# The query loop, the seams between the stages and the gate banks of a fused two-layer kernel rearranged

## The diff under test

- Query loop: the sum of the rotary parts moves from VectorE to GpSimd, directly behind its cosine product; VectorE's sine products read the projection in PSUM instead of its copy in SBUF; the projections cycle through four banks instead of two.
- The statistics of the next group's rows move from behind the query loop into its steps 1 to 6. The diagonal of maxima of head 0 is made inside the loop (at step 12 or 15 of GpSimd's). TensorE computes two units of head 0's scores, and the first rough scores of head 1, in steps 16 and 17.
- End of layer 0: the feed-forward product is ordered by halves of the tokens; the sum, statistics, transposes, the copy of the transposed rows and its bf16 split go by halves.
- Gate blocks: three pairs of banks instead of two, with parts of blocks 1 and 2 issued earlier.
- Seam to the next group: the first half of the next rows is transposed ahead of the last unit of values of the last head, and copied by halves.

```diff
@@ -273,6 +273,10 @@
+def project_bank(i):
+    return (0, 1, 6, 7)[i % 4]
...
@@ -420,16 +432,6 @@
-for i in range(16):
-    u, (q, t) = n * 16 + i, query_step(i)
-    cs = cos[:, TPC * c + t, :].unsqueeze(1).broadcast_to([128, 4, 64])
-    if i >= 2:
-        pool.wait_ge(S["qr_ready"], u - 1)
-    pool.wait_ge(S["qn_ready"], u + 1)
-    nc.gpsimd.tensor_tensor(qr1[:, i % 2], qtok[:, i % 4, :, 64:128], cs, ALU.mult) \
-        .then_inc(S["qc_ready"], 1)
@@ -451,8 +453,12 @@
         .then_inc(S["maxd_ready"], 1)
-    if isinstance(h, int) and h == 0:
-        pool.wait_ge(S["qt_ready"], n * 16 + 16)
+    if not (isinstance(h, int) and h == 0):
+        joined_max(h, par)
+def joined_max(h, par):
+    m = nm[:, :] if c else pm[:, par, 0:TPC]
@@ -478,9 +484,25 @@
-diagonal_max(0, 0)
+for i in range(16):
+    u, (q, t) = n * 16 + i, query_step(i)
+    cs = cos[:, TPC * c + t, :].unsqueeze(1).broadcast_to([128, 4, 64])
+    if i >= 2:
+        pool.wait_ge(S["qr_ready"], u - 1)
+    if i == (15 if c else 12):
+        diagonal_max(0, 0)
+    pool.wait_ge(S["qn_ready"], u + 1)
+    nc.gpsimd.tensor_tensor(qr1[:, i % 2], qtok[:, i % 4, :, 64:128], cs, ALU.mult) \
+        .then_inc(S["qc_ready"], 1)
+    pool.wait_ge(S["qc_ready"], u + 1)
+    pool.wait_ge(S["qrope_parts"], u + 1)
+    nc.gpsimd.tensor_tensor(qtok[:, i % 4, :, 64:128], qr1[:, i % 2], qr2[:, i % 2], ALU.add) \
+        .then_inc(S["qr_ready"], 1)
...
     row_scales(n + 1, 0)
+pool.wait_ge(S["qt_ready"], n * 16 + 16)
+joined_max(0, 0)
@@ -539,9 +561,16 @@
+def copy_turned(i):
+    for g in range(2):
+        act.wait_ge(S["xT_ready"], 2 * i + g + 1)
+        nc.scalar.copy(xnT[:, :, token_half(g)], ps[:, 6 + g, :].rearrange("p (k n) -> p k n", k=KD)) \
+            .then_inc(S["xnT_ready"], 1)
...
 def layer0(n):
-    act.wait_ge(S["xT_ready"], 2 * n + 1)
-    nc.scalar.copy(xnT, ps[:, 6:8, :]).then_inc(S["xnT_ready"], 1)
+    if n == 0:
+        copy_turned(0)
...
@@ -709,6 +737,8 @@
 copy_context(H - 1, 1)
+if n + 1 < B * NC:
+    copy_turned(2 * n + 2)
...
@@ -940,9 +968,20 @@
-row_stats(n, 1, add_feed_forward)
+for g in range(2):
+    add_feed_forward(g)
+    ts = range(2 * g, 2 * g + 2)
+    for t in ts:
+        ins = v.bn_stats(stats[:, t, :], xg[:, c, t, :])
+    linked(ins)
+    for t in ts:
+        ins = v.bn_aggr(mv[:, t, :], stats[:, t, :])
+    linked(ins)
+    s = slice(2 * g, 2 * g + 2)
+    v.tensor_scalar(ve[:, s], mv[:, s, 1], LN_EPS, None, ALU.add).then_inc(S["var_ready"], 1)
+    if g == 0:
+        output(2)
 normalise_rows(n, 1)
-output(2)
@@ -964,10 +1003,12 @@
     last_block_weights()
-dve.wait_ge(S["xnT_ready"], 2 * n + 2)
-linked(v.tensor_copy(XH[:, :, :], xnT))
-v.tensor_tensor(XL[:, :, :], xnT, XH[:, :, :], ALU.subtract) \
-    .then_inc(S["xsplit_ready"], 1)
+for g in range(2):
+    dve.wait_ge(S["xnT_ready"], 4 * n + 3 + g)
+    ts = token_half(g)
+    linked(v.tensor_copy(XH[:, :, ts], xnT[:, :, ts]))
+    v.tensor_tensor(XL[:, :, ts], xnT[:, :, ts], XH[:, :, ts], ALU.subtract) \
+        .then_inc(S["xsplit_ready"], 1)
...
@@ -1053,12 +1094,13 @@
 dve.wait_ge(S["y2_ready"], n + 1)
-linked(v.tensor_tensor(xg[:, c], xg[:, c], token_major_all(6), ALU.add))
+v.tensor_tensor(xg[:, c], xg[:, c], token_major_all(6), ALU.add).then_inc(S["y2_added"], 1)
+dve.wait_ge(S["y2_added"], n + 1)
...
     u, (q, t) = n * 16 + i, query_step(i)
-    src, p = qtok[:, i % 4], i % 2
+    src, p = ps[:, project_bank(i), :].rearrange("p (h c) -> p h c", h=4), i % 2
@@ -1067,13 +1109,6 @@
-def rope_add(i):
-    u, p = n * 16 + i, i % 2
-    dve.wait_ge(S["qc_ready"], u + 1)
-    dve.wait_ge(S["qrope_parts"], u + 1)
-    v.tensor_tensor(qtok[:, i % 4, :, 64:128], qr1[:, p], qr2[:, p], ALU.add) \
-        .then_inc(S["qr_ready"], 1)
@@ -1148,23 +1183,38 @@
-        if first and n + 1 < B * NC and u == 0:
-            dve.wait_ge(x_loaded[(n + 1) % NC], ((n + 1) // NC) * 16 + 16)
-            row_stats(n + 1, 0)
+def next_stats(i):
+    xr = xg[:, (n + 1) % NC]
+    if i == 0:
+        dve.wait_ge(x_loaded[(n + 1) % NC], ((n + 1) // NC) * 16 + 16)
+    if i < TPC:
+        ins = v.bn_stats(stats[:, i, :], xr[:, i, :])
+        if i == TPC - 1:
+            linked(ins)
+    elif i == TPC:
+        for t in range(TPC):
+            ins = v.bn_aggr(mv[:, t, :], stats[:, t, :])
+        linked(ins)
+    else:
+        for g in range(2):
+            s = slice(2 * g, 2 * g + 2)
+            v.tensor_scalar(ve[:, s], mv[:, s, 1], LN_EPS, None, ALU.add).then_inc(S["var_ready"], 1)
...
         rope_sin(i)
-    if 1 <= i <= 16:
-        rope_add(i - 1)
...
         q_low(i - 2)
+    if n + 1 < B * NC and 1 <= i <= 6:
+        next_stats(i - 1)
...
         row_max(0, 0, j)
-if c:
-    join_max(0, 0)
+    if c and i == 15:
+        join_max(0, 0)
@@ -1246,14 +1296,14 @@
-def transposes(i):
-    for g in range(2):
+def transposes(i, halves=(0, 1)):
+    for g in halves:
...
             for t in (2 * g, 2 * g + 1):
-                last = nc.tensor.transpose(ps[:, 6 + k, t * 128:t * 128 + 128],
+                last = nc.tensor.transpose(ps[:, 6 + g, (2 * k + t % 2) * 128:(2 * k + t % 2 + 1) * 128],
                                            xn[:, t, k * 128:k * 128 + 128], ident)
-    last.then_inc(S["xT_ready"], 1)
+        last.then_inc(S["xT_ready"], 1)
...
@@ -1383,77 +1433,83 @@
 pe.wait_ge(S["up_copied"], n * 4 + 4)
-for q in range(4):
-    pe.wait_ge(S["act8_ready"], n * 4 + q + 1)
-    for g in range(2):
+for g in range(2):
+    for q in range(4):
+        if g == 0:
+            if q == 3:
+                output(6)
+            pe.wait_ge(S["act8_ready"], n * 4 + q + 1)
...
             last.then_inc(S["y0_ready"], 1)
-    if q:
-        prep(WQ + q)
-output(6, 7)
-stay_awake(2, 14 if prev is None else 8)
+        if q and g == 0:
+            prep(WQ + q)
+output(7)
+stay_awake(2, 10 if prev is None else 8)
...
 transposes(2 * n + 1)
-pe.wait_ge(S["xnT_ready"], 2 * n + 2)
...
 for t in range(TPC):
+    if t % 2 == 0:
+        pe.wait_ge(S["xnT_ready"], 4 * n + 3 + t // 2)
...
 last.then_inc(S["ra_ready"], 1)
-pe.wait_ge(S["xsplit_ready"], n + 1)
 for t in range(TPC):
+    if t % 2 == 0:
+        pe.wait_ge(S["xsplit_ready"], 2 * n + 1 + t // 2)
...
-def gate_up(m):
+def gate_up(m, sides=(0, 1)):
     m0, w = FM[m]
-    if m >= 2:
-        pe.wait_ge(S["hf_ready"], n * NM + m - 1)
+    if m >= 3 and 0 in sides:
+        pe.wait_ge(S["hf_ready"], n * NM + m - 2)
     if m == NM - 1:
-        split3(ps[:, 2 + 2 * (m % 2), :],
+        split3(ps[:, gate_bank(m), :],
...
         return
-    for g in range(2):
+    for g in sides:
         at = m0 + g * (UP + REST)
-        split3(ps[:, 2 + 2 * (m % 2) + g, :],
+        split3(ps[:, gate_bank(m) + g, :],
...
     if m == NM - 1:
-        split3(ps[:, 2 + 2 * (m % 2), :], [((BRH[:, :], BRL[:, :]), (ZH, ZL))], start=False) \
+        split3(ps[:, gate_bank(m), :], [((BRH[:, :], BRL[:, :]), (ZH, ZL))], start=False) \
...
         r = slice(64 * g, 64 * g + 64)
-        last = split3(ps[0:w, 2 + 2 * (m % 2) + g, :],
+        last = split3(ps[0:w, gate_bank(m) + g, :],
...
     pe.wait_ge(S["out_added"], n * TPC)
+gate_up(1, sides=(0,))
...
 for t in range(TPC):
-    last = nc.tensor.transpose(ps[:, 1, t * 128:t * 128 + 128], xaw[:, t, :], ident)
+    last = nc.tensor.transpose(ps[:, 7, t * 128:t * 128 + 128], xaw[:, t, :], ident)
 last.then_inc(S["xawT_ready"], 1)
-gate_up(1)
+gate_up(1, sides=(1,))
+gate_up(2, sides=(0,))
...
@@ -1512,9 +1575,11 @@
 tok = slice(t * 128, t * 128 + 128)
-if i >= 2:
-    pe.wait_ge(S["qn_ready"], u - 1)
-split3(ps[:, i % 2, :],
+if i == 2:
+    pe.wait_ge(S["y2_added"], n + 1)
+if i >= 4:
+    pe.wait_ge(S["qrope_parts"], u - 3)
+split3(ps[:, project_bank(i), :],
...
@@ -1571,8 +1638,10 @@
 if isinstance(h, int) and h == 0:
-    if u < 2:
-        pe.wait_ge(S["qtl_ready"], n * 16 + 15 + u)
+    if score_bank(c, u) < 4:
+        pe.wait_ge(S["qtl_ready"], n * 16 + 13 + score_bank(c, u))
+    else:
+        pe.wait_ge(S["max_ready"], jn(0, NJ - 1) + 1)
@@ -1632,10 +1701,11 @@
 for u in range(NU):
-    if not last:
+    if not last and not (first and u == 0):
...
             rough_scores(h + 1, j)
-    scores(h, u)
+    if not (first and u in early):
+        scores(h, u)
@@ -1644,9 +1714,15 @@
+early = (2, 3) if c else (1, 2)
...
         project(i)
+    else:
+        scores(0, early[i - 16])
+    if i == 17:
+        for j in units(0):
+            rough_scores(1, j)
@@ -1664,10 +1740,13 @@
 for u in range(NU - LAG, NU):
+    if u == NU - 1 and n + 1 < B * NC:
+        pe.wait_ge(S["cv_ready"], (n + 1) * H - 1)
+        transposes(2 * n + 2, halves=(0,))
...
     pe.wait_ge(S["cv_ready"], (n + 1) * H)
-    transposes(2 * n + 2)
+    transposes(2 * n + 2, halves=(1,))
```

(46 more changed lines are left out.)

## The program it belongs to

```python
def _layernorm(x, axis=-1, eps=1e-05):
    m = jnp.mean(x, axis=axis, keepdims=True)
    v = jnp.var(x, axis=axis, keepdims=True)
    return (x - m) / jnp.sqrt(v + eps)
...
xn = _layernorm(x, axis=-1)
x = x + _L0_attn_ref(xn, ...) + _L0_ffn_ref(xn, ...)   # linear attention with 4 memory banks; fp8 gelu feed-forward
xn = _layernorm(x, axis=-1)
x = x + _L1_attn_ref(xn, ...) + _L1_ffn_ref(xn, ...)   # causal attention, 16 heads; gated feed-forward, experts
...
# _L1_attn_ref
q = (x @ wq).reshape(B, T, H, QKD)                       # 128 values without, 64 with rotary positions
q_rope = x * cos + rotate_half(x) * sin
att = softmax(q @ k.T * scale + causal)
return (att @ v) @ wo
# _L1_ffn_ref
hidden = jax.nn.silu(gate) * up                          # gate and up: 688 columns, with shared and expert additions
return hidden @ W_down + ...
```

## Where the time went without the edit

| | |
|---|---|
| time, median of 3 runs | 1022.85 us (1018.85 to 1028.88) |
| the profiled execution: its time, its span | 1016.82 us, 1014.8 us |
| TensorE (PE) busy | 931.5 us, 92% |
| VectorE (DVE) busy | 809.3 us, 80% |
| ScalarE (ACT) busy | 564.2 us, 56% |
| GpSimd (POOL) busy | 247.9 us, 24% |
| granted TensorE clock | 0.996 of full speed |

### One profiled run, no edit

How to read it: one execution, slowest core, us unless ns; L and a number is a source line. 1 busy time by engine, 2 the same in 40 slices (tenths; PEclk the granted TensorE clock), 3 DMA queues, 4 the chain that set the end, 5 groups by cost and what they waited for, 6 DMA issues and landing times.

```text
span 1014.8 us, 24521 instructions
## 1 busy us (share of the span) xinstructions
PE 931.5 (92%) x9005; PEld 605.8 (60%) x9005; DVE 809.3 (80%) x1694; ACT 564.2 (56%) x1114; POOL 247.9 (24%) x312
## 2 busy tenths in 40 slices
PE   4898998998989989999989899899898998999998
PEld 2464545775646556666656654577564655666666
DVE  4778599886775999999967759988677598999993
ACT  1352355776322567777865125577542256778783
POOL 1421034551010322223210103455101032232221
PEclk9899999999999999999999999999999999999999
DMA  9413000000010000000000100000000000000000
GB/s 332 160 38 108 1 1 1 2 0 1 1 42 1 2 1 2 0 0 0 0 1 1 43 1 1 2 1 1 1 1 22 1 1 2 2 0 0 0 1 22
DMA packets 12580, 20.17 MB, mean 20 GB/s; under 512 B 1708, under 2 KB 10908, under 8 KB 12004
## 3 DMA queue, kind: packets, MB, share of 16 engines
q1 hardware_dynamic: 11716, 17.84, 5.1%
q10 hardware_dynamic: 800, 1.45, 0.4%
HBM read 17.19 MB, written 2.10 MB: 19 GB/s over the span
## 4 chain that ended last, share of the span: by engine, by line
PE 67%; DVE 17%; ACT 6%; issue 6%; POOL 2%; DMA 1%; DVEq 0%; ACTq 0%; POOLq 0%
PE ps L1581 5%; PE ps L1583 5%; PE ps L1582 5%; PE ps L1563 5%; PE ps L1244 5%; PE ps L1600 5%; PE ps L1246 4%; PE ps L1245 4%; PE ps L1618 3%; PE ps L1619 3%; PE ps L1617 3%; PE ps L1324 2%; DVE arena L1068 2%; PE ps L1356 2%; PE ps L1310 2%
## 5 line engine op out<-in xcount | busy, mean ns | idle before, releaser
L673 ACT ACTIVATE arena<-ps 128x512 bf16<-128x512 f32 (+1 forms) x352 | 183.1, 520 | 100.0 <-PE ps L1600 78.4
L1105 DVE TENSOR_REDUCE pm<-ps 128x1 f32<-128x512 f32 (+3 forms) x384 | 206.0, 549 | 25.4 <-PE ps L1563 15.8
L1119 DVE TENSOR_TENSOR arena<-ps,arena 128x512 bf16<-128x512 f32 (+1 forms) x352 | 204.3, 589 | 26.0 <-ACT ps L674 24.4
L674 ACT ACTIVATE ps<-ps 128x512 f32<-128x512 f32 (+1 forms) x352 | 182.4, 518 | 0.0
L1617 PE MATMUL ps<-LAT,arena 128*128 128x65 bf16 x1152 | 141.3, 193 | 2.4 <-DVE arena L1119 2.4
L1618 PE MATMUL ps<-LAT,arena 128*128 128x64 bf16 x1152 | 142.0, 195 | 0.0
L1619 PE MATMUL ps<-LAT,arena 128*128 128x65 bf16 x1152 | 140.4, 191 | 0.0
L1581 PE MATMUL ps<-arena,KTH 128*128 (+4 forms) x384 | 125.0, 325 | 0.3
L1582 PE MATMUL ps<-arena,KTH 128*128 (+4 forms) x384 | 125.0, 326 | 0.0
L1563 PE MATMUL ps<-KTH,arena 128*128 128x512 bf16 (+3 forms) x384 | 117.0, 325 | 7.4 <-DVE pm L1105 7.4
L1583 PE MATMUL ps<-arena,KTL 128*128 (+4 forms) x384 | 123.4, 326 | 0.0
(11 more groups left out here) (256 smaller groups left out, 2132.9 us busy)
## 6 DMA issues: line engine op xcount, KB each, us to landing
xg<-x_dram SPq DMA_DIRECT2D x4, 512.0 KB, 3.9
arena<-wg_dram SPq DMA_DIRECT2D x1, 2048.0 KB, 13.1
arena<-wqT_dram SPq DMA_DIRECT2D x1, 2048.0 KB, 10.7
arena<-wo_dram SPq DMA_DIRECT2D x1, 2048.0 KB, 9.3
out_dram<-xg SPq DMA_DIRECT2D x4, 512.0 KB, 3.0
arena<-wgu_dram SPq DMA_DIRECT2D x1, 1376.0 KB, 13.2
const<-const_dram ACTq DMA_DIRECT2D x1, 1088.0 KB, 11.5
arena<-wl_dram SPq DMA_DIRECT2D x1, 1024.0 KB, 16.3
```

The source lines that it names most:

```text
L673: nc.scalar.activation(PH[:, p, cols], s, ACT.Exp)
L674: nc.scalar.activation(s, s, ACT.Exp).then_inc(S["ph_ready"], 1)
L1105: v.tensor_reduce(pm[:, par, at:at + 1], ps[:, bank, 0:w], AX.X, ALU.max, negate=True) \
L1119: v.tensor_tensor(PL[:, p, cols], ps[:, score_bank(c, u), cols], PH[:, p, cols], ALU.subtract) \
```

## A guess before measuring

TensorE was taken to bound most of the kernel but to wait for others where the change acts. Query loop 4 x 3.5, halves 4 x 2.0 and seam 3 x 1.2 sum to 25.6 us, so 997 us, range 985 to 1013 us.

## Measured

The kernel now needs 3.0% less time.

The changed kernel took 988.16 us (median of 6 runs, 986.06 to 994.30), the kernel before 1020.85 us in the 6 runs beside it. The ratio is 0.9697, with a 95% interval of 0.9661 to 0.9733: 3.0% faster, 32.7 us by the medians. The profiled execution took 994.30 us and spans 992.5 us, the slowest of the six, at a mean granted clock of 0.982. It is 22.5 us faster than the profiled execution of the kernel before, where the medians are 32.7 us apart; the traces so show less of a gain than the times do.

A forecast was written before the change was run, and what follows sets the result against it.

The forecast's parts named there:

- VectorE sets the pace of the query loop, and GpSimd's product holds up its sine product: Query step: VectorE works about as long as the step; its 0.81 us sine product and GpSimd's 0.76 us product hinder each other.
- GpSimd's pair fits into a step: Query loop: GpSimd's product of 0.76 us and the sum, estimated the same, fit in a step of some 2.0 us.
- The query loop and the wait behind it give 3.5 us a group, 14 us in all: Query loop and stretch behind it: of 5.3 us TensorE idle time, 3.5 us come back per group, in four groups.
- Early scores, early maxima and statistics fill the wait behind the loop: Stretch behind the query loop, TensorE idle 1.3 us: work moved into the loop fills it, counted within 3.5 us per group.
- Four banks let TensorE run ahead: Query loop: four projection banks let TensorE run ahead; no size of its own, counted within 3.5 us per group.
- Halves at the end of layer 0 give 2.0 us four times: End of layer 0: one half's statistics, transposes and copies overlap the other's product, returning 2.0 us of 3.2 us idle.
- The seam gives 1.2 us three times: Seam between groups: 1.2 us of TensorE's 3.4 us idle time come back, three times.
- The third pair of gate banks gives nothing: Gate blocks: the third pair of banks counts as nothing, since TensorE is nearly full there.
- the main term: Query loop and the wait behind it: relieving VectorE of the sum and freeing its sine products, 4 x 3.5 us.
- the heads of the attention, counted as nothing: Main loop of the heads: no gain counted, since TensorE is nearly full there.

## Looking back

### Why the prediction was right, and where its terms were off

The forecast was 997 us, 25.6 us less than 1022.85 us, and the kernel took 988.16 us, 32.7 us less than the 1020.85 us measured beside it. The main cause is the relief of VectorE in the query loop: its rotary sum went to GpSimd, and its sine products read PSUM, where GpSimd's products don't hold them up. The loop stretch below is that from the first copied projection of a group to its first exponential, summed over the four groups; c = 0 marks groups 0 and 2, c = 1 groups 1 and 3. With only the rotary sum put back on VectorE and the sine products put back on the SBUF copy, all else left changed, the kernel took 1008.1 us and the loop stretch 146.5 us, against 125.6 us in the changed kernel and 147.4 us before: 20.9 of the loop's 21.8 us. By the ratios to the kernel before, 0.9889 and 0.9697, the two are worth about 20 of some 31 us.

- **VectorE sets the pace of the query loop, and GpSimd's product holds up its sine product: right.** With the sine products alone reading SBUF again, one of them took 0.78 us beside a GpSimd product and 0.28 us alone, and the loops took 6.7 us more. With the sum alone back, they took 10.2 us more. Together they cost more than the two added up (20.9 against 16.9 us); that TensorE's own work covers a part of either is my reading of this, and no run shows it. The Trainium skill (GPSIMD Engine Reference, section 1, Specifications) says that GpSimd's SBUF interfaces are shared with VectorE, with contention where a VectorE instruction has two SBUF inputs; the traces agree, 0.81 us with two SBUF inputs and 0.28 us with one of them in PSUM.
- **GpSimd's pair fits into a step: right.** The sum on GpSimd took 0.73 us, as its product does, 1.5 us in a step of 1.7 to 1.8 us on average.
- **The query loop and the wait behind it give 3.5 us a group, 14 us in all: mis-sized.** They gave 6.3 us in a group with c = 0 and 4.6 us in one with c = 1, 21.8 us in all. The step that failed took the idle time of TensorE, 5.3 us in group 1, as the bound of what can come back, and then two thirds of it. It is no bound. In group 0 TensorE was idle for 4.5 us of the stretch before and the stretch became 6.3 us shorter; these are its windows, before and changed:

```profile
128.30:164.50 36.20, 31.72 (x171) 16.29 (x169) 33.35 (x69) 18.64 (x33) 13.90 (x18) 1.00 0.00 1
143.50:173.40 29.90, 29.68 (x177) 18.10 (x178) 22.23 (x62) 17.37 (x33) 25.66 (x36) 1.00 0.00 1
```

TensorE's busy time fell by 2.0 us, though it had two units of scores more to do there; in group 1 it fell from 32.17 to 30.70 us. A matmul that stands alone shows 0.38 us, in a row they start 0.22 us apart, so broken rows show as busy.
- **Early scores, early maxima and statistics fill the wait behind the loop: right for c = 0, wrong for c = 1.** With the sum, the PSUM operand and the banks alone on the kernel before the loop stretch was already 126.1 us. The early parts took 2.1 us off the way to the last exponential, over all four groups: they saved 2.1 us in each group with c = 0 and lost 1.1 us in each with c = 1. There the maxima's diagonal stands on GpSimd ahead of the last cosine product, and TensorE waits 1.89 us ahead of the last turn, where it waits 1.34 us without the early parts, and then 1.62 us for the diagonal. So the first exponential comes within 0.2 us of the same place, but from the ninth on each comes 1.1 us later: behind the last turn VectorE's low parts and row maxima come late too, and TensorE waits 1.14 us for these. The early parts with the diagonal behind the last product were not tried, so that it is the cause stays a reading of these rows of the changed kernel:

```profile
356.91 1.04 POOL L453 TENSOR_TENSOR maxd<-identb,nm 128x512 bf16<-128x512 bf16 x1 [1.74 <-issue]
357.91 0.72 POOL L495 TENSOR_TENSOR arena<-arena,const 128x256 f32<-128x256 f32 x1
358.71 0.72 POOL L499 TENSOR_TENSOR arena<-arena 128x256 f32<-128x256 f32 x1
...
359.49 0.66 PE L1594 MATMUL ps<-const,arena 128*128 128x128 f32 x4 [1.89 <-POOL arena L499]
...
360.80 0.69 DVE L1116 TENSOR_TENSOR arena<-ps,arena 128x512 bf16<-128x512 f32 x1 [2.83 <-ACT arena L674]
...
362.14 0.39 PE L1630 MATMUL ps<-KTH,arena 128*128 128x512 bf16 x1 [1.14 <-DVE pm L1140]
```

- **Four banks let TensorE run ahead: nearly nothing.** With two banks the loops took 0.9 us more.
- **Halves at the end of layer 0 give 2.0 us four times: about half.** Layer 0 became 1.4 us shorter in each of groups 1 to 3, 4.2 us in all. In group 0 nothing of it shows beside the loss at the start.
- **The seam gives 1.2 us three times: near.** It gave 4.9 us in all, 1.6 us each. No run took the halves, the seam or the gate banks alone; but the stretches of all three agree within 0.1 us in the traces of all six kernels that have these parts, whatever their query loop.
- **The third pair of gate banks gives nothing: wrong.** From the router's tanh to the first copied projection 1.8 us went in each of groups 1 to 3, 5.4 us. The marks inside this stretch show it behind the start of the gate blocks: from the router's tanh to the end of the last gate tanh it took 22.9 us instead of 24.7 us in group 1. The step that failed counted the stretch as nothing because TensorE is nearly full there; it was idle for 2.1 us of 36.0 us, and 1.8 us came back. In group 0, where weights are prepared between the blocks, it gave nothing.
- **Not foreseen: the start of the kernel.** The new order of the feed-forward product left TensorE idle for 2.44 us instead of 1.13 us between pieces of weight preparation in group 0, and the granted clock fell from 1.0 to 0.5. From the first of these pieces to the router's tanh it took 28.8 us, and 20.9 us with the old order in that group alone, with which the kernel took 982.1 us, a ratio of 0.9627 against 0.9697; the two intervals overlap. The rest of the 15.3 us that the changed kernel's profiled execution lost at its start lies ahead of these pieces, where the clock fell at 30 to 50 us. It did so before the change too (0.71 in the window of 30 to 40 us, 0.63 in the changed kernel), and no run shows it to be of the change's doing.

The range held, and the mechanism of the main term too, but that the total came so near is partly luck. By the traces the loop gave 7.8 us more than forecast, the gate banks 5.4 us, the seam 1.3 us and the heads of the attention, counted as nothing, 1.1 us; the halves gave 3.8 us less, and the new order took some 8 us at the start. That adds up to about 30 us, where the times show 31 to 33 us.

### What to carry to other kernels

Where VectorE paces a loop beside GpSimd, look for VectorE operations of two SBUF operands that end when GpSimd's ends; reading one operand from PSUM, where the data still stands, freed them here (0.28 us against 0.81 us), and the longer hold on the banks cost under 1 us in the loops even with two banks instead of four. Count what leaves the pacing engine, and don't cap the gain by TensorE's idle time, as its busy time shrinks too when its rows of matmuls close up: 6.3 us came back here where 4.5 us had been idle. When work is put in another order for the steady state, look separately at the first pass: here the same order took four matmuls from between two pieces of preparation, and the first pass took 8 us more, with the clock at half for about 10 us.

### What the runs showed of the hardware

- A VectorE product with both operands in SBUF that started 0.10 us behind a GpSimd product of 0.73 to 0.76 us took 0.78 to 0.81 us instead of 0.28 us, so it ended just behind GpSimd's. The same product with one operand in PSUM took 0.28 us. GpSimd's own time hardly grew: its median was 0.73 us before and in the changed kernel, its longest 0.83 us before and 0.74 us in the changed one.
- A gap of 2.44 to 2.46 us on TensorE, after which it was busy without a break, was followed by about 10 us at a granted clock of 0.5 in all five kernels traced with the new order of the feed-forward product. Behind a gap of 1.13 to 1.14 us at the same place, with the old order, sixteen fp32 matmuls of 64 columns took 2.00 us in all three kernels traced, instead of 3.55 to 3.68 us; in one of these the clock fell some 2 us later all the same. The Trainium skill (TensorE: Matmul & The Clock Gate, What's actually happening) says that the gate sets the clock by how busy TensorE has been recently; the rows of the five agree, and the last one shows that the length of the gap alone doesn't decide it.
